# Order of the terms in TensorE's split products: high part of the data first, the wait for its low part behind them

**Profiler page.** One profiled execution on the slowest core, in us unless ns is written; L12 is line 12 of the kernel. 1 busy time (PEld: TensorE's weight loads), 2 busy tenths in 40 slices (PEclk: granted clock), 3 DMA queues, 4 the chain that ended last, 5 costly groups with the idle time before them and its releaser, 6 DMA issues.

```text
span 1135.7 us, 27187 instructions
## 1 busy us (share of the span) xinstructions
PE 1095.1 (96%) x9686; PEld 1019.2 (90%) x9718; DVE 909.3 (80%) x2738; ACT 887.3 (78%) x2734; POOL 384.3 (34%) x496
## 2 busy tenths in 40 slices
PE   9889999999999999999999999999999999999874
PEld 8779999999999999999999999999999999999763
DVE  4668888888888888888888888888888888888754
ACT  5557887788888778788877878887787888788654
POOL 1333233342323343333334333333433233342421
PEclk8999999999999999999999999999999999999988
DMA  8000010000000000000000000000000000000000
GB/s 280 20 20 14 17 30 29 2 29 29 28 28 28 28 0 28 28 28 28 28 27 1 28 28 28 28 28 16 12 28 28 28 28 28 9 9 20 10 11 29
DMA packets 27875, 32.35 MB, mean 28 GB/s; under 512 B 2694, under 2 KB 23434, under 8 KB 27578
## 3 DMA queue, kind: packets, MB, share of 16 engines
q1 hardware_dynamic: 27184, 31.47, 8.7%
q10 hardware_dynamic: 650, 0.34, 0.1%
HBM read 23.41 MB, written 8.39 MB: 28 GB/s over the span
## 4 chain that ended last, share of the span: by engine, by line
PE 93%; DVE 3%; ACT 1%; issue 1%; DMA 0%; POOL 0%; ACTq 0%; POOLq 0%; DVEq 0%
PE b L392 40%; PE d L392 16%; PE d L589 10%; PE d L563 5%; PE d L448 3%; PE b L670 3%; PE b L649 3%; PE b L548 2%; PE b L416 2%; PE b L623 1%; PE b L604 1%; PE b L419 1%; PE b L502 1%; PE b L414 1%; PE b L659 1%
## 5 line engine op out<-in xcount | busy, mean ns | idle before, releaser
L741 ACT ACTIVATE qk_p<-d,qk_max 128x128 f32<-128x128 f32 x512 | 178.9, 411 | 2.5 <-DVE qk_max L1004 2.5
L907 POOL TENSOR_TENSOR h_res<-h_res,b_r 128x256 f32<-128x256 f32 x64 | 47.1, 756 | 304.2 <-ACT h_res L732 304.2
L884 POOL TENSOR_TENSOR vare<-mv,eps 128x2 f32<-128x2 f32 x96 | 62.1, 647 | 250.6 <-DVE mv L967 250.6
L392 PE MATMUL b<-wo_w_high,gat_gp_high 128*128 128x258 f32 x512 | 145.0, 283 | 1.7 <-issue 1.3
L392 PE MATMUL b<-wo_w_high,gat_gp_low 128*128 128x258 f32 x512 | 144.6, 282 | 0.0
L392 PE MATMUL b<-wo_w_low,gat_gp_high 128*128 128x258 f32 x512 | 144.2, 282 | 0.0
L751 ACT ACTIVATE wh<-d 128x1024 f32<-128x1024 f32 x64 | 65.6, 1025 | 91.6 <-PE d L392 91.6
L1004 DVE CUSTOM_DVE_ANT_0 d<-d,mask 128x128 f32<-128x128 f32 x512 | 130.1, 325 | 2.0 <-issue 2.0
L932 POOL TENSOR_TENSOR gat_gp_low<-gat_g,gat_gp_high 128x1024 fp32r<-128x1024 f32 x32 | 76.2, 2381 | 161.7 <-ACT gat_gp_high L831 161.7
L589 PE MATMUL d<-add_pt,wh 128*128 128x128 f32 x1024 | 128.0, 278 | 2.0 <-ACT wh L751 2.0
L741 ACT ACTIVATION_READ_ACCUMULATOR qk_p<-d,qk_max 128x1 f32 x512 | 129.4, 253 | 0.0
(11 more groups left out here) (186 smaller groups left out, 3565.4 us busy)
## 6 DMA issues: line engine op xcount, KB each, us to landing
x_in<-in_xT SPq DMA_DIRECT2D x32, 256.0 KB, 2.9
x_res<-in_x SPq DMA_DIRECT2D x32, 256.0 KB, 2.9
out_x<-out_s SPq DMA_DIRECT2D x32, 256.0 KB, 2.2
gat_g<-in_W_headsT SPq DMA_DIRECT2D x1, 1024.0 KB, 5.3
wh<-in_W_heads SPq DMA_DIRECT2D x2, 512.0 KB, 9.0
qk_p<-in_W_outT SPq DMA_DIRECT2D x1, 1024.0 KB, 10.9
shared<-in_W_out SPq DMA_DIRECT2D x1, 1024.0 KB, 13.3
qk_pt<-in_w SPq DMA_DIRECT2D x2, 256.0 KB, 9.0
```

The costliest lines, as they stand in the source:

```text
L392: mm = pe.matmul(dst, lhs[a][k], rhs[b][k], start=(k == 0 and i == 0), stop=(k == n - 1 and i == 2))
L741: a = act.activation(qk_p[:, r, ob, b, :], at(f"qk_scores_{half}")[:, j * P:(j + 1) * P], ACT.Exp, bias=mx[:, j:j + 1], scale=-1.0, accum_ ...
L884: pool.tensor_tensor(vare[:], var, eps[:], ALU.add).then_inc(vare_ready, 1)
L907: p = pool.tensor_tensor(h_res[:, b], h_res[:, b], b2_r[:], ALU.add)
```

**Starting point.**

| what | value |
|---|---|
| time, median of 3 runs (lowest to highest) | 1139.37 us (1137.47 to 1139.64) |
| time of the profiled execution | 1137.51 us |
| span of its profile | 1135.7 us |
| TensorE matmuls, busy | 1095.1 us (96%), 9686 instructions |
| TensorE weight loads, busy | 1019.2 us (90%), 9718 instructions |
| VectorE busy | 909.3 us (80%) |
| ScalarE busy | 887.3 us (78%) |
| GpSimd busy | 384.3 us (34%) |
| TensorE busy from 400 to 700 us of the span | 300.00 us, granted clock 1.00 |
| share of TensorE in the chain that ended last | 93% |
| TensorE's waits for low parts over the whole span | mha_t_low 2.0 us, gat_gp_low 1.9, x_t_low 1.2, hid_p_low 1.0 |

**Computes.**

```
def gat_heads(x, adj, W, a):
    Wh = einsum('bnf,hfo->bhno', x, W)
    e = leaky_relu(f1[:, :, :, None] + f2[:, :, None, :])     # f1, f2: Wh times the halves of a
    return einsum('bhnm,bhmo->bhno', softmax(where(adj > 0, e, -1e9)), Wh)

def L0(x):                                                    # W_heads: 4 x 256 x 256, W_out: 1024 x 256
    h = elu(gat_heads(x, adj, W_heads, a_heads)) -> [B, N, 1024]
    out = elu(gat_heads(h, adj, W_out, a_out))
    y = relu(out @ w1 + b1) @ w2 + b2 + out
    return layernorm(y) * ln_gamma + ln_beta

def L1(h):
    q, k, v = h @ Wq.T + bq, h @ Wk.T + bk, h @ Wv.T + bv     # 8 heads of 32
    out = softmax(masked(q k^T / sqrt(32))) v
    return out @ Wo.T + bo

x = layernorm(x + L0(x)); x = layernorm(x + L1(x))
```

**Modification.** In proj, ffn1, wh2, ffn2, f_t, q and k, each accumulated sum of products now goes through all terms with the high part of the activations first (high x high and high x low weights of each chunk), then waits for the low part of the activations, and then goes through the terms with the low part. Matmuls and weight loads stay the same in number and operands. In proj, ffn1, ffn2, q and k the wait stands in the loop over the two halves, so it is issued twice per product; ffn2 also gets a wait for the high part of its data. v and wh, whose parts are both waited for earlier, keep their order.

```diff
--- before.py
+++ after.py
@@ -393,6 +393,21 @@
                                        stop=(k == n - 1 and i == 2))
                 return mm
 
+            def high_products(dst, data, weights, stationary):
+
+                for k in range(len(data[0])):
+                    for w in weights:
+                        pair = (data[0][k], w[k]) if stationary else (w[k], data[0][k])
+                        pe.matmul(dst, *pair, start=(k == 0 and w is weights[0]), stop=False)
+
+            def low_products(dst, data, weights, stationary):
+
+                n = len(data[1])
+                for k in range(n):
+                    pair = (data[1][k], weights[0][k]) if stationary else (weights[0][k], data[1][k])
+                    mm = pe.matmul(dst, *pair, start=False, stop=(k == n - 1))
+                return mm
+
             def chunks(pair, index):
                 return [[index(t, k) for k in range(KC)] for t in pair]
 
@@ -462,20 +477,24 @@
                     pe.wait_ge(*read("proj", it))
                     ps = at("proj")
                     pe.wait_ge(act_done["mha_t_high"], n_e)
-                    pe.wait_ge(dve_done["mha_t_low"], n_e)
-                    for b in range(G):
-                        mm = split_product(ps[:, b * F:(b + 1) * F], chunks(mha_t, lambda t, k: t[:, k, b, :]),
-                                           chunks(wp_w, lambda t, k: t[:, k, :]))
+                    for b in range(G):
+                        product = (ps[:, b * F:(b + 1) * F], chunks(mha_t, lambda t, k: t[:, k, b, :]),
+                                   chunks(wp_w, lambda t, k: t[:, k, :]), True)
+                        high_products(*product)
+                        pe.wait_ge(dve_done["mha_t_low"], n_e)
+                        mm = low_products(*product)
                     mm.then_inc(pe_done["proj_done"], 1)
                 if D:
                     pe.wait_ge(*read("ffn1", it))
                     ps = at("ffn1")
                     pe.wait_ge(act_done["gat2_high"], n_d)
-                    pe.wait_ge(dve_done["gat2_low"], n_d)
                     for fc in range(KC):
-                        mm = split_product(ps[:, fc * F:(fc + 1) * F],
-                                           chunks(w1_w, lambda t, k: t[:, k, fc * P:(fc + 1) * P]),
-                                           chunks(gat2_gp, lambda t, k: t[:, k].rearrange("p b n -> p (b n)")))
+                        product = (ps[:, fc * F:(fc + 1) * F],
+                                   chunks(gat2_gp, lambda t, k: t[:, k].rearrange("p b n -> p (b n)")),
+                                   chunks(w1_w, lambda t, k: t[:, k, fc * P:(fc + 1) * P]), False)
+                        high_products(*product)
+                        pe.wait_ge(dve_done["gat2_low"], n_d)
+                        mm = low_products(*product)
                     mm.then_inc(pe_done["ffn1_done"], 1)
                 if it.first(2):
                     pe.wait_ge(prepared["idents_ready"], 4)
@@ -484,9 +503,11 @@
                     pe.wait_ge(*read(f"wh2_{b}", it))
                     ps = at(f"wh2_{b}")
                     pe.wait_ge(gat_high[b], n_b)
+                    product = (ps[:, 0:F + 2], [[t[:, b, k, :] for k in range(K1)] for t in gat_gp],
+                               [[t[:, k, :] for k in range(K1)] for t in wo_w], True)
+                    high_products(*product)
                     pe.wait_ge(gat_low[b], n_b)
-                    mm = split_product(ps[:, 0:F + 2], [[t[:, b, k, :] for k in range(K1)] for t in gat_gp],
-                                       [[t[:, k, :] for k in range(K1)] for t in wo_w])
+                    mm = low_products(*product)
                     mm.then_inc(pe_done[f"wh2_done_{b}"], 1)
 
                 if B:
@@ -504,10 +525,13 @@
 
                     pe.wait_ge(*read("ffn2", it))
                     ps = at("ffn2")
-                    pe.wait_ge(dve_done["hid_low"], n_d)
-                    for b in range(G):
-                        mm = split_product(ps[:, b * F:(b + 1) * F], chunks(hid_p, lambda t, k: t[:, k, b, :]),
-                                           chunks(w2_w, lambda t, k: t[:, k, :]))
+                    pe.wait_ge(act_done["hid_high"], n_d)
+                    for b in range(G):
+                        product = (ps[:, b * F:(b + 1) * F], chunks(hid_p, lambda t, k: t[:, k, b, :]),
+                                   chunks(w2_w, lambda t, k: t[:, k, :]), True)
+                        high_products(*product)
+                        pe.wait_ge(dve_done["hid_low"], n_d)
+                        mm = low_products(*product)
                     mm.then_inc(pe_done["ffn2_done"], 1)
                 if B:
                     wh2_product(1)
@@ -616,23 +640,25 @@
                 if X:
                     pe.wait_ge(*read("f_t", it))
                     ps = at("f_t")
+                    product = (ps[:, 0:G * P], chunks(x_t, lambda t, k: t[:, k].rearrange("p b n -> p (b n)")),
+                               [[wf_w[:, k, :] for k in range(KC)]], False)
                     pe.wait_ge(act_done["x_t_high"], n_x)
+                    high_products(*product)
                     pe.wait_ge(dve_done["x_t_low"], n_x)
-                    for k in range(KC):
-                        for i, part in enumerate(x_t):
-                            mm = pe.matmul(ps[:, 0:G * P], wf_w[:, k, :], part[:, k].rearrange("p b n -> p (b n)"),
-                                           start=(k == 0 and i == 0), stop=(k == KC - 1 and i == 1))
+                    mm = low_products(*product)
                     mm.then_inc(pe_done["f_t_done"], 1)
 
                 def qk_product(name, w):
                     pe.wait_ge(act_done["x1_t_high"], n_d)
-                    pe.wait_ge(dve_done["x1_t_low"], n_d)
                     pe.wait_ge(*read(name, it))
                     ps = at(name)
                     for ob in range(OB):
-                        mm = split_product(ps[:, ob * F:(ob + 1) * F],
-                                           chunks(w, lambda t, k: t[:, k, ob * P:(ob + 1) * P]),
-                                           chunks(x1_t, lambda t, k: t[:, k].rearrange("p b n -> p (b n)")))
+                        product = (ps[:, ob * F:(ob + 1) * F],
+                                   chunks(x1_t, lambda t, k: t[:, k].rearrange("p b n -> p (b n)")),
+                                   chunks(w, lambda t, k: t[:, k, ob * P:(ob + 1) * P]), False)
+                        high_products(*product)
+                        pe.wait_ge(dve_done["x1_t_low"], n_d)
+                        mm = low_products(*product)
                     mm.then_inc(pe_done[f"{name}_done"], 1)
 
                 if D:
```

**After the run.** Change in run time: -0.4%.

| | before | after |
|---|---|---|
| time, median (lowest to highest), 6 runs each | 1139.39 us (1137.47 to 1140.6) | 1134.36 us (1133.36 to 1136.0) |
| ratio to before, 95% interval | | 0.996 (0.9947 to 0.9973) |
| time of the profiled execution | 1137.51 us | 1133.36 us |
| span of its profile | 1135.7 us | 1131.4 us |
| TensorE matmuls, busy | 1095.1 us | 1092.0 us |

What follows compares the result with a forecast made beforehand. TensorE was taken to bound the kernel where the change acts. A steady sum of about 0 and 1 to 2 us gained at the pipeline's ends gave 1138.0 us, range 1133.5 to 1141.5.

Steps and rivals of the forecast that it cites:

- the prediction of no change: Whole kernel: about 1138.0 us; chance 0.55 of a time within 0.2% of before.
- Its rival of 1134 us: At mha_t: not truly held by ScalarE's copy, so 32 x 0.17 = 5.4 us come off; faster was given 0.29.
- the steady iterations would gain about nothing: Steady part: the query product's 0.17 us becomes idle time ahead of mha_t, so the sum is about 0.
- the query product would give back 0.17 us: Query product, each iteration: high terms first remove a late start of 0.09 and a long first matmul's 0.08 us.
- such a gain would be lost ahead of mha_t: At mha_t, behind the query product: it waits for ScalarE's copy of the transposed probabilities, so 0.17 us becomes idle time.
- The ends: Pipeline fill and drain: low-part waits of 6.1 us each hide four high matmuls, 0.5 us; together 1 to 2 us.
- the forecast gain: In the fill, part of the ends' 1 to 2 us: each low-part wait can hide four high matmuls, 0.5 us.
- added waits are free: All changed products: satisfied waits cost nothing, as ffn1 starts 0.12 us behind proj despite three of them.

**Why the prediction of no change was wrong, and what made the kernel 0.4% faster.**

The kernel went from 1139.39 to 1134.36 us. Forecast were 1138.0 us, with a change of no more than 0.2% as the likeliest outcome and a range from 1133.5 to 1141.5 us. The measured time lies in that range, but at its fast end and by luck: the gain came from a wait that the prediction did not name. Its rival of 1134 us came close to the number as well, by something that did not happen (that the query product's gain would pass mha_t, the product behind it).

**The main cause is one wait, that of ffn2 for the low part of its data.** In the steady iterations of the kernel before, VectorE ended that low part at 630.12 us and ffn2 started 0.15 us later; it was the last thing that ffn2 waited for, with the same 0.15 us in every steady iteration. With its high terms first, ffn2 starts 0.35 us behind the start of the four transposes ahead of it instead of 0.51. With ffn2 alone changed the kernel took 1135.11 us (ratio to before 0.9965, 95% interval 0.995 to 0.9981). With everything changed but this wait back ahead of ffn2, it took 1138.93 us (0.9992, 0.9979 to 1.0005).

**That the steady iterations would gain about nothing is the step that failed, because the search for waits stopped at the first one found.** They gained 0.094 us each. TensorE counted as busy in all 300.00 us from 400 to 700 us, and the list of open waits showed nothing there. The prediction knew that short waits hide behind such a number, and recognised one by a start 0.14 us after the end of a low part, 0.09 us later than the pace of the matmuls ahead allows, and by a first matmul of 0.36 us instead of 0.28. It named only the query product, and none of the other products of the diff. The product ffn2, in the same iteration, starts in the same way 0.15 us after the end of its low part. (Its first matmul of 0.36 us tells nothing: behind the transposes it is as long in the changed kernel, where nothing is waited for. Only the distance to the end of the low part does.) A busy share hides such gaps: in the trace of before, records of 0.28 us start 0.12 us apart, so 0.1 us more between two starts leaves no idle time. The Trainium skill (Perfetto Trace Analysis, "Tensor Engine Instruction (MATMUL, LD_WEIGHTS)") states that the end of a matmul in the profile is estimated from the size of the instruction and not observed. These overlapping records fit that.

**That the query product would give back 0.17 us was wrong too, for a reason in the code.** It waits for the low part of x1_t twice: for its data, and for its PSUM bank b7, where the transposed x1 stands from which VectorE makes that low part. The change moved the first wait and left the second. In the changed kernel it still started 0.15 us behind the end of the low part. With the query product in bank b4 it started 0.12 us behind the matmul ahead of it, with no break.

**That such a gain would be lost ahead of mha_t was right.** With the query product in bank b4, its last matmul started 0.17 us earlier in the iteration, mha_t only 0.03 us earlier, held by ScalarE's copy of the transposed probabilities, and the iteration stayed at 33.209 us against 33.202. In the kernel as changed this step had nothing to act on. ffn2 differs in that nothing of the kind stands behind it: the next products, wh2, wh and the transposes, all run earlier by 0.09 to 0.13 us, to the end of the iteration.

**The ends came near the forecast in size, but only a part of that is shown to be the change.** Forecast was that the open waits for low parts at both ends, 6.1 us in all, would give back 0.5 us each, 1 to 2 us together. Where one wait can be followed, at the last proj, 0.5 us is what it gave: the open wait of 2.0 us for the low part of mha_t became one of 1.0 us for its high part, four high matmuls ran ahead of the wait for the low part, and the distance from mha_t to the end of proj fell from 4.41 to 3.87 us (3.86 with the wait of ffn2 put back, 4.36 and 4.37 in the two experiments that keep the old order in proj). A further 0.31 us had come off early in the drain (the time behind the start of the thirtieth transposes of x1): the transposes of the probabilities started 23.19 us into it instead of 23.50, with the wait of ffn2 put back too, and at 23.50 in those two. The drain as a whole became 2.06 us shorter (90.77 to 88.71), but it took 89.03 us with the old order and thirteen waits more, and 91.42 us with the new order and the query product in bank b4. The granted clock, 0.89 in the mean of the drain before and after, was 0.84 and 0.83 in these two, so the drains cannot be compared term by term, and what else of the 2.06 us is due to the change stays open.

In the fill the forecast gain did not arrive. The first ffn1 waited 1.50 us for its low part before, and 0.78 us for its high part after. But the product behind it, wh2, then waited 0.71 us instead of 0.19 for VectorE to be done with the attention scores in its bank, and the kernel after, 0.33 us late ahead of these two products, was 0.33 us late at wh2 too.

**That added waits are free was right, for waits that are already met.** Thirteen more waits per iteration in the kernel before left it at 1138.09 us (0.9995, 0.9977 to 1.0013).

The account for the whole span of the two profiled executions: 2.62 us from the 28 steady iterations, 2.06 us from the drain, less 0.38 us lost at the start, gives 4.3 us. Two more things in it stay open. Of the 0.156 us that ffn2 saves per iteration only 0.094 arrive; the rest goes in steps of 0.01 to 0.02 us at several products (proj, k, wh), unchanged wh among them, and with ffn2 alone changed 0.117 arrive. The added waits account for 0.02 us at most. And the start moves from kernel to kernel: the second transposes of x1 begin between 112.66 and 115.44 us in the six traces. With ffn2 alone changed and with the query product in bank b4, 1.3 us of this is lost where the granted clock was 0.66 in the mean from 36 to 41 us of the span (part of it at the lower level, 1.2 GHz) against 1.00 before; TensorE had been as busy in the 26 us ahead (24.6 us in the bank's case, 24.8 before, 23.4 with ffn2 alone). With thirteen waits more, 2.8 us are lost in the first 13 us, ahead of the first group, for a reason that no run shows. This is why the times are compared by their ratios and the mechanism by the length of an iteration.

**What to carry to other kernels.**

A saturated engine in the profile can still wait in every iteration: on TensorE look at the distances of starts, and at each product that a change touches compare its first start with the end of what it waits for. A wait that is moved behind the first terms gains only where nothing else holds the product for the same event, so look up who last reads its PSUM bank. Then follow the saving to the next wait behind it: ffn2 handed most of its gain on to the end of the iteration, the query product lost nearly all of it at the next product. At the ends of a pipeline, compare more than one trace before a microsecond is put down to a change: here the drains of six kernels lay between 88.71 and 91.42 us, and not in the order of what was changed in them.

**What the runs showed of the hardware.**

A wait in the middle of an accumulation that is already met cost TensorE next to nothing: with 13 more per iteration of 33.3 us, an iteration grew by 0.02 us. A wait that was just missed cost more than its length. The query product of the kernel before started 0.09 us late, and its second matmul came 0.20 us behind its first instead of 0.12, so 0.17 us went for a low part that ended 0.05 us ahead of the start that was possible (614.07 against 614.12 us). From the recorded end on VectorE to the recorded start on TensorE it took 0.14 to 0.15 us, at both ffn2 and the query product of the kernel before and in each of the 28 steady iterations. The Trainium skill (Perfetto Trace Analysis, "Tensor Engine Instruction (MATMUL, LD_WEIGHTS)") has the wait for semaphores ahead of the move to the execution queue and of the prefetch of the data. From that order it would follow that a matmul that waits cannot prefetch ahead; the long first matmul fits that, but no run here separates the two parts.
